# A post-LN attention and mixture-of-experts layer: input projections moved from a stage of their own into the attention's steps

## What was changed

One block takes the place of three. The first two pairs are projected before the steps begin, through separate banks (`AHEAD = 2`). Pair p of the others is projected within steps 2(p-2) and 2(p-2)+1: the transposes and q in the even step, k and v in the odd one, all through one bank, `ps_f`, each user of which waits for the reader of the one before. That bank comes from the exponentials: `ps_b` has three banks, of which the middle one is used in every head pair, the outer ones in turn. v no longer goes to HBM and back: ScalarE writes it from PSUM to `vp`, which holds six units. The bias of v is folded into the output bias once. ScalarE's separate pass that wrote `full` is left out: q and k go from PSUM straight to their first part, and VectorE takes the rest from PSUM. Normalization of x, and of the routed rows, goes from VectorE to GpSimd; the clearing memsets of `ks` and `vp` go from GpSimd to VectorE. The scatter of a unit's rows comes one step later. `experts` uses the attention's banks and its `prob`, asks for the weights of the first two experts early in the steps, adds the residual and b2 before the result of the second matrix is there, starts each row tile's scatter by itself and takes the last chunk in two halves. Constants are loaded through ScalarE's queue, those that the first projections need first.

```diff
-        ps_b = ctx.enter_context(nc.psum_tensor("a_ps_b", [P, 4, 2 * S], F32))
+    ps_b = ps("ps_b", [P, 3, 2 * S])
+    ps_f = ps("ps_f", [P, PAIR])
...
-        ps_q = ctx.enter_context(nc.psum_tensor("ps_q", [P, 2, PAIR], F32))
...
+    def banks(p):
+        if p < AHEAD:
+            return dict(x=ps_f[:], q=ps_b[:, 0], k=ps_b[:, 1], v=ps_b[:, 2])
+        return dict(x=ps_f[:], q=ps_f[:], k=ps_f[:], v=ps_f[:])
...
+        def exp_bank(hp, e):
+            return 1 if e == 0 else 2 * (hp % 2)
...
         def exp_pass(u, hp, e, kt):
-            if e == 1 and kt == 0:
+            if kt == 0:
...
-                wait(pe, exp_done, 8 * u.n + hp - 1)
+                wait(pe, exp_done, 8 * u + hp - e)
...
-            ins = nc.tensor.matmul(ps_b[:, 2 * (hp % 2) + e, kt * n:(kt + 1) * n],
+            ins = nc.tensor.matmul(ps_b[:, exp_bank(hp, e), kt * n:(kt + 1) * n],
...
+        def project_inputs(u, i):
+            p = first_pair(u)
+            if p is not None:
+                turn_x(p, i) if i < 2 else project_in(p, "q", i - 2)
+            p = second_pair(u)
+            if p is not None:
+                project_in(p, "k", i) if i < 2 else project_in(p, "v", i - 2)
...
+            at = (hp, e)
+            if at == (1, 0):
+                project_inputs(u, 0)
...
+            if at == (1, 1):
+                project_inputs(u, 1)
...
+            if at == (5, 0):
+                project_inputs(u, 2)
...
+            if at == (5, 1):
+                project_inputs(u, 3)
...
     ScalarE, between the exponentials of a step
+                exponential(u, 1)
...
+            if first is not None:
+                scale_shift(first)
+            if second is not None:
+                first_part_k(second)
...
+                exponential(u, 3)
+            if second is not None:
+                second_part(second)
...
+                exponential(u, 5)
...
+            if first is not None:
+                first_part_q(first)
+            if second is not None:
+                place_v(second, 0)
+            if there(u):
+                exponential(u, 6)
+            if second is not None:
+                place_v(second, 1)
...
     VectorE
+            if at == (3, 0) and second is not None:
+                take_rest_k(second)
...
+            if at == (7, 0):
...
+                if first is not None:
+                    take_rest_q(first)
```

More of the change, by code:

```diff
@@ L30 @@
 PAIR = 2 * S
-NPAIR = T // PAIR
 LPAIR = B * LW // PAIR
+NPAIR = LPAIR + T // PAIR
+LU = 2 * LPAIR
+U = LU + B
+AHEAD = 2
 TERMS = 6
 STACK = TERMS * DH
+HALF = 64
 MASKROW = STACK
@@ L39 @@
 KEXP = MAXROW + 3
-HALF = P // 2
 E, F = 8, 512
@@ L53, in wait @@
 def wait(eng, sem, value):
[L55 to L67, removed]
+    if value > 0:
+        eng.wait_ge(sem, value)
+hold = wait
 class Chain:
@@ L82, in link, with is_local, there, routes @@
         self.k += 1
-        hold(eng, self.sem, self.base + self.k)
+        eng.wait_ge(self.sem, self.base + self.k)
     def end(self):
         assert self.k == self.steps, (self.k, self.steps)
[L89 to L126, removed]
 def rows(ap, start, count):
     return ap[bass.ds(start, count)]
[L134 to L147, removed]
+def is_local(u):
+    return u < LU
+def there(u):
+    return 0 <= u < U
+def routes(u):
+    return LU <= u < U
+def batch(u):
+    return u - LU
 def build(nc, x, wqkv, bqk, bv_row, ln_cols, wo, bo_row, wg, w1, b1, w2, b2,
@@ L185, in build @@
[L185 to L203, removed]
@@ new lines, in sb, with sem @@
+    def sb(name, shape, dt=F32):
+        return ctx.enter_context(nc.sbuf_tensor(name, shape, dt))
+    def sem(name):
+        return ctx.enter_context(nc.semaphore(name))
+    w1_sb = sb("w1_sb", [P, 2, F])
+    w2_sb = sb("w2_sb", [P, 2, FT, D])
+    b1_sb = sb("b1_sb", [P, 2, FT])
+    b2_sb = sb("b2_sb", [P, 2, D])
+    rows_sb = sb("rows_sb", [P, 4, CT, ROW])
+    xT = sb("xT", [P, 2, CH])
+    xb = sb("xb", [P, CT, D])
+    z = sb("z", [P, 2, CT, D])
+    stats = sb("e_stats", [P, CT, 6])
@@ new lines, in experts @@
+    mv = sb("e_mv", [P, 2, CT, 2])
+    veps = sb("e_veps", [P, 2, CT])
+    rstd = sb("e_rstd", [P, 2, CT])
+    res = sb("res", [P, 4, CT, D])
+    dest = sb("dest", [P, 4, CT], U32)
+    hT = lent["hT"][:].rearrange("p a b -> p (a b)")[:, 0:2 * FT * CH].rearrange("p (k f n) -> p k f n", k=2, f=FT)
+    ps_x, ps_h, ps_y = lent["ps_x"], lent["ps_h"], lent["ps_y"]
+    w_loaded = [sem("w_loaded0"), sem("w_loaded1")]
+    rows_loaded = [sem(f"rows_loaded{h}") for h in range(4)]
+    rows_turned = sem("rows_turned")
@@ new lines, in experts, with steps @@
+    xT_ready = sem("e_xT_ready")
+    hidden = sem("hidden")
+    hT_ready = sem("hT_ready")
+    y_ready = sem("e_y_ready")
+    y_read = sem("e_y_read")
+    xb_ready = sem("xb_ready")
+    stats_taken = sem("e_stats_taken")
+    var_ready = sem("e_var_ready")
+    z_stats = sem("z_stats")
+    rstd_ready = sem("e_rstd_ready")
+    res_ready = sem("res_ready")
+    scattered = [sem(f"e_scattered{h}") for h in range(4)]
+    LASTK = NCH - 1
+    def steps(step):
+        for k in range(NCH):
+            step(k, k // 4, k % 4, k >= NCH - 4)
@@ new lines, in load_w @@
+    def load_w(sp, e, ie, he):
+        wait(sp, y_read, 2 * e - 2)
+        sp.dma_start(w1_sb[:, he], rows(w1, e, 1).rearrange("o k f -> (o k) f")).then_inc(w_loaded[he], 16)
+        sp.dma_start(w2_sb[:, he], rows(w2, e, 1).rearrange("o (g p) d -> p (o g) d", p=P)).then_inc(w_loaded[he], 16)
+        sp.dma_start(b1_sb[:, he], rows(b1, e, 1).rearrange("o p g -> (o p) g")).then_inc(w_loaded[he], 16)
+        sp.dma_start(b2_sb[:, he], rows(b2, e, 1).to_broadcast([P, D])).then_inc(w_loaded[he], 16)
@@ new lines, in first_weights, with sync, load_rows, step @@
+    def first_weights(sp):
+        load_w(sp, 0, 0, 0)
+        load_w(sp, 1, 0, 1)
+    def sync(sp):
+        def load_rows(k, h):
+            wait(sp, z_stats, k - 3)
+            sp.dma_start(rows_sb[:, h], rows(routed_t, CT * k, CT).rearrange("t p r -> p t r")).then_inc(rows_loaded[h], 16)
+        def step(k, i, h, last):
+            if not (last and h > 0):
+                load_rows(k + 3, (h + 3) % 4)
+            if h % 2 == 1 and not last:
+                load_w(sp, 2 * i + h // 2 + 2, i + 1, h // 2)
+        for h in range(3):
+            sp.wait_ge(routed_scattered[h], 32 * len(range(h, B, 3)))
+        for k in range(3):
+            load_rows(k, k)
+        steps(step)
@@ new lines, in tensor, with turn, up, down_tiles @@
+    def tensor(pe):
+        def turn(k, ih, h):
+            pe.wait_ge(rows_loaded[h], 16 * (ih + 1))
+            wait(pe, xT_ready, k)
+            for t in range(CT):
+                last = nc.tensor.transpose(ps_x[:, t * P:(t + 1) * P], rows_sb[:, h, t, 0:D], c["ident"][:])
+            last.then_inc(rows_turned, 1)
+        def up(k, hk, ie, he):
+            pe.wait_ge(xT_ready, k + 1)
+            pe.wait_ge(w_loaded[he], 64 * (ie + 1))
+            for f in range(FT):
+                wait(pe, hT_ready, FT * (k - 1) + f + 1)
+                nc.tensor.matmul(ps_h[f], w1_sb[:, he, f * P:(f + 1) * P], xT[:, hk],
+                                 start=True, stop=True).then_inc(hidden, 1)
+        def down_tiles(bank, he, hk, tiles):
+            for t in tiles:
+                for f in range(FT):
+                    last = nc.tensor.matmul(ps_y[:, bank, t * D:(t + 1) * D], hT[:, hk, f, t * P:(t + 1) * P],
+                                            w2_sb[:, he, f], start=(f == 0), stop=(f == FT - 1))
+            last.then_inc(y_ready, 1)
+        def down(k, he, hk):
+            pe.wait_ge(hT_ready, FT * (k + 1))
+            wait(pe, y_read, k - 1)
+            if k == LASTK:
+                down_tiles(hk, he, hk, (0, 1))
+                pe.wait_ge(y_read, LASTK)
+                down_tiles(1 - hk, he, hk, (2, 3))
+            else:
+                down_tiles(hk, he, hk, range(CT))
+        def step(k, i, h, last):
+            if not (last and h == 3):
+                up(k + 1, (h + 1) % 2, i + (h + 1) // 4, ((h + 1) // 2) % 2)
+            if not (last and h >= 2):
+                turn(k + 2, i + (h + 2) // 4, (h + 2) % 4)
+            down(k, (h // 2) % 2, h % 2)
+        turn(0, 0, 0)
+        turn(1, 0, 1)
+        up(0, 0, 0, 0)
+        steps(step)
@@ new lines, in scalar, with copy_x, relu, step @@
+    def scalar(act):
+        def copy_x(k, hk):
+            act.wait_ge(rows_turned, k + 1)
+            wait(act, hidden, FT * (k - 1))
+            nc.scalar.copy(xT[:, hk], ps_x[:]).then_inc(xT_ready, 1)
+        def relu(k, he, hk):
+            wait(act, y_ready, k - 1)
+            for f in range(FT):
+                act.wait_ge(hidden, FT * k + f + 1)
+                nc.scalar.activation(hT[:, hk, f], ps_h[f], ACT.Relu, bias=b1_sb[:, he, f:f + 1]).then_inc(hT_ready, 1)
+        def step(k, i, h, last):
+            if not (last and h == 3):
```

(78 more changed lines are left out.)

2034 lines of the change are left out of this document (962 added, 1072 removed).

## The computation

```python
def _mha(q, k, v, w_in, b_in, w_out, b_out, n_head):
    ...
    qp = (q @ wq.T + bq) * dh ** (-0.5)
    kp = k @ wk.T + bk
    vp = v @ wv.T + bv
    ...
    s = jnp.einsum('bqhd,bkhd->bhqk', qh, kh)
    a = jax.nn.softmax(s, axis=-1)
    o = jnp.einsum('bhqk,bkhd->bqhd', a, vh).reshape(B, Lq, D)
    return o @ w_out.T + b_out
...
def _moe_forward(x, Wg, W1, b1, W2, b2):
    ...
    gates = jax.nn.softmax(tokens @ Wg, axis=-1)
    idx = jnp.argmax(gates, axis=1)
    ...        # each expert takes its first C = 1024 tokens, in order
    hidden = jax.nn.relu(jnp.einsum('ech,ehf->ecf', expert_in, W1) + b1[:, None, :])
    expert_out = jnp.einsum('ecf,efh->ech', hidden, W2) + b2[:, None, :]
    out = jnp.einsum('tec,ech->th', combine, expert_out)
...
x = _layernorm(x + local + glb)        # both of _layer_norm(x) with their own g, b
x = _layernorm(x + _moe_forward(x))
```

## The kernel as it stood

| | before |
|---|---|
| time, median of 3 runs | 871.48 us (871.33 to 876.47) |
| the profiled execution's own time | 870.36 us |
| its span | 868.5 us, 19170 instructions |
| TensorE busy | 681.2 us (78%) |
| TensorE weight loads busy | 386.9 us (45%) |
| VectorE busy | 580.4 us (67%) |
| ScalarE busy | 497.2 us (57%) |
| GpSimd busy | 432.8 us (50%) |
| DMA | 104.79 MB, 121 GB/s on the mean |
| mean granted TensorE clock | 0.917 |

### Its profile

How to read it: one execution, slowest core, us unless ns; L and a number is a source line. 1 busy time by engine, 2 the same in 40 slices (tenths; PEclk the granted TensorE clock), 3 DMA queues, 4 the chain that set the end, 5 groups by cost and what they waited for, 6 DMA issues and landing times. The chain is left out here.

```text
span 868.5 us, 19170 instructions
## 1 busy us (share of the span) xinstructions
PE 681.2 (78%) x6424; PEld 386.9 (45%) x6424; DVE 580.4 (67%) x1746; ACT 497.2 (57%) x827; POOL 432.8 (50%) x1042
## 2 busy tenths in 40 slices
PE   1665652776988999999999998999999717999980
PEld 1433330443434444444444444444444414777760
DVE  4675652565678888888888888888888410555561
ACT  0675760453657777777777777777777603444420
POOL 4454541212125555555565555555555630577775
PEclk9998985597899999999999999999999957999995
DMA  4399997235564232323332333323232103343410
GB/s 129 134 341 298 365 336 281 75 87 133 113 147 118 80 98 79 104 83 106 83 106 82 102 88 91 96 81 96 79 101 62 39 27 95 84 126 98 120 38 29
DMA packets 165074, 104.79 MB, mean 121 GB/s; under 512 B 15268, under 2 KB 157181, under 8 KB 164976
## 3 DMA queue, kind: packets, MB, share of 16 engines
q1 hardware_dynamic: 160880, 95.75, 38.3%
q0 software_dynamic: 4096, 7.81, 2.6%
HBM read 52.42 MB, written 50.46 MB: 118 GB/s over the span
## 5 line engine op out<-in xcount | busy, mean ns | idle before, releaser
L979 DVE TENSOR_REDUCE a_mx<-a_ps_a 128x2 f32<-128x512 f32 (+1 forms) x576 | 363.9, 652 | 84.8 <-PE a_ps_a L722 84.0
L888 ACT ACTIVATE a_prob<-a_ps_b 128x1024 f32<-128x1024 f32 (+1 forms) x288 | 281.4, 978 | 137.5 <-PE a_ps_b L738 136.4
L722 PE MATMUL a_ps_a<-ks,qs 56*128 56x256 bf16 (+1 forms) x1152 | 202.3, 278 | 49.4 <-DVE a_mx L979 26.6
L738 PE MATMUL a_ps_b<-qs,ks 59*128 59x256 bf16 (+1 forms) x1152 | 219.7, 276 | 21.2 <-DMA qs<-a_mT 20.6
L764 PE MATMUL a_ps_o<-a_prob,vp 128*32 128x256 f32 (+1 forms) x2304 | 153.5, 387 | 0.0
L738 PEld LDWEIGHTS a_ps_b<-qs,ks 59*128 59x128 bf16 x1152 | 93.7, 96 | 82.6 <-issue 35.4
L722 PEld LDWEIGHTS a_ps_a<-ks,qs 56*128 56x128 bf16 x1152 | 73.5, 96 | 108.1 <-DVE a_mx L979 84.3
L1206 POOL DMA_INDIRECT routed<-a_row,a_slot x64 | 66.4, 1037 | 76.7 <-DVE a_slot L1090 62.6
L764 PEld LDWEIGHTS a_ps_o<-a_prob,vp 128*32 128x32 f32 x2304 | 62.0, 113 | 53.6 <-issue 29.9
L1385 ACT ACTIVATE hT<-e_ps_h,b_sb 128x512 f32<-128x512 f32 x64 | 44.0, 687 | 62.5 <-PE e_ps_h L1337 59.8
L1467 POOL DMA_INDIRECT out<-res,dest x64 | 65.5, 1024 | 20.2 <-issue 19.9
(11 more groups left out here) (101 smaller groups left out, 1041.1 us busy)
## 6 DMA issues: line engine op xcount, KB each, us to landing
qs<-q_stack SPq DMA_DIRECT2D x144, 96.0 KB
ks<-k_stack SPq DMA_DIRECT2D x144, 96.0 KB
q_stack<-part SPq DMA_DIRECT2D x18, 384.0 KB, 4.0
k_stack<-part SPq DMA_DIRECT2D x18, 384.0 KB, 3.9
v_rows<-v_sb SPq DMA_DIRECT2D x18, 256.0 KB, 3.7
q_stack<-part SPq DMA_DIRECT2D x18, 256.0 KB, 3.9
k_stack<-part SPq DMA_DIRECT2D x18, 256.0 KB, 3.4
vc<-v_rows SPq DMA_DIRECT2D x36, 128.0 KB, 2.9
```

Of the source, the lines that this page charges most:

```text
L722: ins = nc.tensor.matmul(ps_a[:, e, qt * S:qt * S + keys.stop - keys.start], qs[half, h, hp, qt * P:(qt + 1) * P], ks[half, h, hp, keys], ...
L738: ins = nc.tensor.matmul(ps_b[:, 2 * (hp % 2) + e, kt * n:(kt + 1) * n], ks[half, u.mod(2), hp, kt * P:(kt + 1) * P], qs[half, u.mod(2), h ...
L888: nc.scalar.activation(prob[:, hp, 0:2 * n].rearrange("p (a n) -> p a n", a=2), ps_b[:, 2 * (hp % 2):2 * (hp % 2) + 2, 0:n], ACT.Exp).then ...
L979: nc.vector.reduce_max(mx[:, u.mod(2), :, col], ps_a[:, e].rearrange("p (t k) -> p t k", t=2)[:, :, 0:k], axis=AX).then_inc(max_done, 1)
```

## A guess before measuring

TensorE was taken to set the pace of the steady attention, VectorE close behind. From 871 us, 105 off the front, 61 given back in the steps and 11 off the end made 816 us, between 780 and 850 with 8 chances in 10.

## Timing with the edit

New time over old: 0.926, so faster.

The kernel with the change takes 809.25 us (median of 4 runs, 806.47 to 812.04) and the one before 873.5 us beside it. The ratio is 0.926 (95% interval 0.921 to 0.932): 64 us less. It was forecast at 816 us.

A forecast was written before the change was run, and what follows sets the result against it.

The forecast's parts named there:

- The front: Before the first exponential: only two pairs stay ahead of it, so it comes at an estimated 50 us instead of 155, saving 105.
- TensorE's time for the projections: In the steps: a pair costs TensorE 2.7 us, so 1.35 us more in each of 32 steps.
- ScalarE, for which the prediction added 2.3 us a step: In the steps: ScalarE gains about 2.3 us a step, the 1.04 us copy largest, and could just take it.
- The lent bank: In the steps: half of each score pair waits for the exponential just before it, adding 0.55 us a step.
- The end: After attention: early weights and no block ends take 8 us off before the experts and 3 in the last chunk.
- The strongest way to the other side: Steps: three banks chain exponential, scores and fills, 18.5 us for 14.5; about 883 us; slower by over 1% had 0.04.

## Looking back

### Why the prediction was right, and where its terms were wrong

The main cause of the 64 us is that the projections of 16 of the 18 pairs run inside the attention's steps, and no longer ahead of them. With the changed kernel altered in that alone, all pairs projected and stored ahead of the steps, it took 847.4 us instead of 809.25: 38 us. The overlap takes 116.6 us off the front and puts 79.5 us into the steps; the remaining 26 us of gain come from the rest of the rewriting. (The all-ahead kernel has a front 9 us longer than the old one; against the old front the shares are 28 and 36 us.) The direction and the range were right, and for the reason given. That the forecast of 816 us came within 7 us is in good part luck: one term was misread from its rows, one cost that did not come stood in for one that had no term, and a gain had no term either.

- **The front.** The prediction let the first exponential come at 50 us instead of 155 and took off 105 us. It came at 47.9 us instead of 155.5: 107.7 us. Right, and for the reason given: two pairs, a store, a load and the first maxima.
- **TensorE's time for the projections.** The prediction charged 2.7 us a pair, 1.35 us more in each of 32 steps, since TensorE paces the steps. The kernel whose steps have no stores took 15.3 and 15.8 us a step in turn, 15.57 on the mean, against 14.22 us with all pairs projected ahead: 1.35 us. The number agrees by luck. The rows count records, and each of these float32 projections left two: the front projects k with one matmul a pair, and 80 us of it show 22 records for 11 pairs (below, the copies of k out of PSUM, one a pair). The 0.67 and 0.15 us are thus halves, and read so the same rows give about 4.6 us a pair, 2.3 us a step, at the front's granted clock of 0.82; the forecast's own sum would then be, by estimate, about 847 us (871 - 105 + 32 x 2.87 - 11). At full clock one pair took 3.26 us (below, its 16 records). In the steps TensorE's busy time rose by 1.77 us each, from 13.56 (190.8 of 200 us at 14.22 us a step) to 15.33 (197.0 of 200 at 15.57), that is 3.5 us a pair. The step grew by less because TensorE had stood idle for 0.66 us of it and then for 0.24.

```profile
L441 ACT ACTIVATE full<-ps_k,bqk_sb 128x512 f32<-128x512 f32 x11 | 7.5, 680 | 0.0
```

```profile
102.76:106.02 3.26, 3.26 (x16) 2.12 (x16) 1.68 (x2) 2.08 (x4) 1.41 (x2) 1.00 1.06 355
```

- **How much room was below it.** With hardly any projection left on TensorE either, the steps fell only to 15.0 us on the mean, where the chain runs mostly through GpSimd, which has both normalizations. ScalarE, for which the prediction added 2.3 us a step, was busy for 1.6 us more a step (12.5 against 10.9) and did take it.
- **The lent bank.** The prediction added 0.55 us a step, 18 us in all, since half of each score pair waits for the exponential just before it. This step failed. With all pairs ahead, three banks and four both gave 14.22 us a step, and 847.4 and 843.4 us in all; and in the changed kernel, projections included, TensorE stood for an exponential for 2.2 us in all steps together. ScalarE does wait longer at the start of a step (0.98 against 0.50 us), but TensorE has the maxima's scores, the product with v and the small work between, so it hardly ever stands for a bank.
- **What stood in its place: the transfer queue.** The prediction gave the six stores of each pair no price. With those of pairs 2 to 17 left out the kernel took 773.6 us, 36 us less (39 by the steps of the profiled executions). SyncE issues one transfer after another; in a steady even step the six stores took it 4.2 us, the maxima that the fifth head pair waits for were issued 2.9 us late behind them, and TensorE stood for 1.9 us. Over all steps it stood 23.7 us less for the maxima without the stores, and its same matmuls took 15.9 us less, at a granted clock of 0.97 instead of 0.94. Most of the loss, 24 us, lay in the first nine steps: there the longest wait was 5.6 us, and the clock was 0.80 where it is 0.90 without the stores. Moving the stores behind those maxima made it 878 us, since a load then stood until the stores had landed; with that wait taken away too it was 823 us, since the next unit's maxima came late. The run without stores left out the transfers themselves as well as their place in the queue, so their traffic is in the 36 us; but the one that only moved them shows that their place alone can move the time by 69 us. The Trainium skill, "DMA: Bandwidth & Descriptors", section "Issuing engines are not separate DMA queues", says that issuing from several engines at once saves only the time on the sequencer, which is usually small against the transfer. For one store the trace agrees: an issue took 0.45 to 0.94 us, and in the run where a load waited for them they had landed about 4 us after the last issue. Six in a row are still 4.2 us of a 17.3 us step for whatever stands behind them.
- **A leaner body.** The prediction kept the rest of a step as it was, and read it as 14.5 us where the starts of the exponentials show 14.8. With all pairs ahead the new body's steps took 14.2 us and the whole of them 507.9 us against 529.6: 21.7 us that no term had. TensorE stood there for VectorE's reading of the scores for 7.0 us instead of 23.9, and for the copies of the maxima for 1.5 instead of 18.1. Putting the normalization of the routed rows back on VectorE brought 0.26 us a step back and left the 7.0 us as they were; which other part of the new body shortened the waits stays open.
- **The end.** The prediction took 8 us off the bridge between attention and experts and 3 off the last chunk. The bridge gave 2.5 and the experts 11.8, 14.3 in place of 11. The direction was right and the places were not: the bridge ends with TensorE waiting for rows, and it still waits for the scatter of the last rows and their load; the tail behind the experts' last matmul went from 25 to 16.5 us. The weights' early load shows within the experts: before, TensorE stood for 3.6 us for the rows of the second chunk, which were asked for behind the weights, and now it does not.

So the steps' lengthening, forecast as 61 us and measured as 57.8, was 40 for the projections (548.1 against 507.9 us) and 39 for the stores (587.5 against 548.1), less 22 for the leaner body, where the forecast had 43 for TensorE and 18 for the bank.

The strongest way to the other side, exponential and scores in one chain with 18.5 us a step, did not come: with all pairs ahead, steps of three banks are as long as those of four.

### What to carry to other kernels

A stage that leaves the engines half idle can be worth moving into a stage that another resource paces; here it gave 116.6 us and took 79.5. The price per step can be estimated in advance from the busy time of the pacing engine, less what it stands idle; divide the busy time by the pairs or tiles done, not by the records, since one instruction of the program can leave several. Count the transfer queue as one more engine in that sum: add up its issue times in the step that gets the most of them, and look at what stands behind the new ones and at whether something behind them waits for their landing. Price a wait of the pacing engine by more than its length where the granted clock falls behind it. Before charging for a lent buffer, ask whether the engine that waits for it has other work to do first.

### What the runs showed of the hardware

- An issue on SyncE's queue took 0.3 to 1.0 us in most cases here, one load of a stack just ahead of the stores 1.7 us, and the six stores together 4.2 us; a copy of the maxima (6 KB) landed 1.9 us after its issue ended.
- TensorE's clock can cost extra behind a wait. In the changed kernel TensorE stood through 153 to 156 us, and the granted clock of the next 9 us was 0.50, the lower of its two levels, 1.2 and 2.4 GHz; eight matmuls with v took 1.01 us there and 0.57 at the higher level. In the run where no load waited for a store, a wait of 1.6 us was followed by windows at 0.78 and 0.65, which are means over both levels; in the changed kernel a wait of 1.9 us at 421.8 left the clock at 1.00, so the length of a wait does not tell by itself. The Trainium skill, "TensorE: Matmul & The Clock Gate", section "Part 1: The HAM clock gate (the "warmup" mystery)", says that the gate follows how busy the array has been recently; by that rule, the trace agrees: both times the clock fell behind a stretch in which TensorE had stood.
- The same normalization of 128 x 128 elements took 0.80 us on GpSimd in the changed kernel and 0.34 us on VectorE in the kernel before. Put back on VectorE in the new body, it took 0.34 to 0.91 us, 0.57 in the median; why is not known. The move was no loss, as long as GpSimd's chain, at 15.0 us a step, stayed under TensorE's 15.57.
